# VectorE's two small SBUF copies in a recurrence, written as a maximum over an axis of one element

## What was changed

VectorE's two copies of odd rows of `hi` into the free rows of `lo` become reductions with the maximum. Their input gets a fourth axis of one element, and the reduction is over that axis, so the values written are the same. Nothing else changes.

```diff
                     for k in range(2 * T):
                         done = states0(way) + T * g + k
                         v.wait_ge(hi_ready, done + 1)
-                        nc.vector.tensor_copy(spare_of(lo[:, k % LOS], Y), odd_rows(k, 0))
-                        nc.vector.tensor_copy(spare_of(lo[:, k % LOS], X), odd_rows(k, 64))
+                        nc.vector.tensor_reduce(spare_of(lo[:, k % LOS], Y), odd_rows(k, 0).unsqueeze(3), AX.X, ALU.max)
+                        nc.vector.tensor_reduce(spare_of(lo[:, k % LOS], X), odd_rows(k, 64).unsqueeze(3), AX.X, ALU.max)
                         if not (first and k == 0):
```

## What the kernel has to compute

```python
def _L1_conv_ref(x, down_w, down_b, right_w, right_b, left_w, left_b):
    def _conv1d(x, w, b):          # K = 5 taps, 48 -> 48 channels, padding 2
        ...
    def step(w, b):
        def f(carry, inp):
            nxt = inp + _conv1d(carry, w, b)
            return (nxt, nxt)
        return f
    xs = jnp.moveaxis(x, 2, 0)
    _, d_rest = jax.lax.scan(step(down_w, down_b), d0, xs[1:])      # down
    ...                                                             # then up, right, left
```

## Baseline

| What | Value |
|---|---|
| time, median of 3 runs | 11159.24 us (11158.66 to 11163.76) |
| the profiled execution: its time, its span | 11163.16 us, 11161.6 us |
| mean granted TensorE clock | 0.961 |
| busy over the span: PE, DVE, ACT, POOL | 9281.8, 9261.1, 6486.3, 2802.6 us |
| busy from 8000 to 9000 us: PE, DVE, ACT, POOL | 830.74, 977.65, 662.90, 499.04 us |
| GpSimd sums in that stretch | 387 (one a step) |
| from 10600 us on: PE, DVE | 0.00, 174.31 us |

### Profiler output for the unedited kernel

The page is one execution under the profiler, slowest core; times in us unless marked ns, Lnnn a source line. Parts: engine busy times, 40 slices in busy tenths (PEclk is TensorE's granted clock), DMA queues, the critical chain, the costliest instruction groups (busy, mean ns, idle before and its releaser), DMA issues. The chain is left out here.

```text
span 11161.6 us, 201419 instructions
## 1 busy us (share of the span) xinstructions
PE 9281.8 (83%) x66142; PEld 8312.0 (74%) x66142; DVE 9261.1 (83%) x15547; ACT 6486.3 (58%) x11050; POOL 2802.6 (25%) x2285
## 2 busy tenths in 40 slices
PE   4999999999999999997888888888888888888200
PEld 4999999999999977776777777776777777777200
DVE  8888887777777756668999999999999999999433
ACT  3777777777777744445666555555666665555100
POOL 0000000000000000003544544444454445555100
PEclk9999999999999999999999999999999999999655
DMA  8888876666666669995555456666555546666799
GB/s 259 169 169 168 171 160 133 129 132 134 132 132 133 132 193 291 291 291 147 154 158 147 135 148 151 149 151 154 146 152 158 148 123 158 149 148 154 300 431 397
DMA packets 735870, 2003.00 MB, mean 179 GB/s; under 512 B 59952, under 2 KB 601984, under 8 KB 642016
## 3 DMA queue, kind: packets, MB, share of 16 engines
q1 hardware_dynamic: 591232, 1598.47, 56.9%
q10 hardware_dynamic: 110208, 251.95, 6.4%
q0 software_dynamic: 34304, 151.01, 5.3%
HBM read 1296.36 MB, written 704.64 MB: 179 GB/s over the span
## 5 line engine op out<-in xcount | busy, mean ns | idle before, releaser
L1560 POOL TENSOR_TENSOR lines<-hi,lo 96x512 f32<-96x512 f32 x2048 | 2653.2, 1295 | 2708.5 <-DVE lo L1510 2704.5
L1404 PE MATMUL scan_ps<-lo,scan_high 128*96 128x256 f32 x12264 | 1965.6, 295 | 881.5 <-DVE lo L1510 881.5
L1404 PEld LDWEIGHTS scan_ps<-lo,scan_high 128*96 128x96 f32 x12264 | 1480.7, 162 | 1355.9 <-DVE lo L1510 1354.9
L1504 DVE CAST lo<-hi 32x256 fp32r<-32x256 f32 x2048 | 2237.5, 1093 | 67.4 <-ACT hi L1591 3.8
L464 PE MATMUL conv_ps<-tap_low,x_high 128*128 128x432 f32 (+2 forms) x6144 | 1908.0, 311 | 0.0
L464 PE MATMUL conv_ps<-tap_high,x_low 128*128 128x432 f32 (+2 forms) x6144 | 1905.7, 310 | 0.0
L464 PE MATMUL conv_ps<-tap_high,x_high 128*128 128x432 f32 (+2 forms) x6144 | 1881.4, 306 | 13.8 <-DVE x_edge L666 7.3
L1591 ACT CAST hi<-scan_ps 96x512 fp32r<-96x512 f32 x2048 | 1193.1, 583 | 595.9 <-PE scan_ps L1404 587.4
L1581 ACT ACTIVATE scan_ps<-lines,scan_bias 96x256 f32<-96x256 f32 x1532 | 859.5, 561 | 1099.4 <-DVE scan_ps L1497 1099.1
L1510 DVE TENSOR_TENSOR lo<-scan_ps,hi 96x512 fp32r<-96x512 f32 x2048 | 1406.3, 687 | 39.9 <-PE scan_ps L1404 12.3
L1404 PE MATMUL scan_ps<-hi,scan_low 128*96 128x256 f32 x8176 | 1315.1, 282 | 0.0
(11 more groups left out here) (154 smaller groups left out, 13290.8 us busy)
## 6 DMA issues: line engine op xcount, KB each, us to landing
raw<-x SPq DMA_DIRECT2D x764, 256.0 KB, 4.9
v_blocks<-xs ACTq DMA_DIRECT2D x128, 768.0 KB, 4.5
v_in<-v_blocks SPq DMA_DIRECT2D x64, 1536.0 KB, 13.9
d_rows<-lines SPq DMA_DIRECT2D x32, 3072.0 KB, 17.2
u_cols<-lines SPq DMA_DIRECT2D x128, 768.0 KB, 12.1
r_cols<-lines SPq DMA_DIRECT2D x32, 3072.0 KB, 17.2
l_rows<-lines SPq DMA_DIRECT2D x128, 768.0 KB, 12.1
fin_x<-x_scan SPq DMA_DIRECT2D x24, 4096.0 KB, 31.0
```

The source lines that it names most:

```text
L1404: return nc.tensor.matmul(ps[:, k % SLOTS, x], taps[rows, TAPS_OF[way], at], of[rows, x_in, :, shift:shift + LQ], start=False, stop=False, ...
L1504: nc.vector.tensor_copy(spare_of(lo[:, k % LOS], Y), odd_rows(k, 0))
L1560: nc.gpsimd.tensor_tensor(to, high, low, ALU.add).then_inc(state_done, 1)
```

## A guess before measuring

VectorE was taken to set the recurrences' pace, with TensorE nearly level after the change: a step from 2.60 to 2.12 us, 0.48 us over 2048 steps, 983 us gained, giving 10180 us, range 10020 to 10420 us.

## Timing with the edit

The kernel now needs 10.2% less time.

The kernel takes 10029.49 us (median of 4 runs, 10018.03 to 10031.13) where the kernel before took 11158.95 us beside it. The ratio is 0.8985, with a 95% interval of 0.897 to 0.9001: 1129 us less. The profiled span is 10028.2 us.

What follows compares the result with a forecast made beforehand.

Steps and rivals of the forecast that it cites:

- The first copy's 1093 ns are a wait for GpSimd: VectorE's first copy in each recurrence step: held up by GpSimd's sum, not working; as a reduction 0.67 us cheaper.
- A reduction costs about 420 ns: Each replaced copy on VectorE: 256 elements at about 1 ns each and 160 ns beside, if GpSimd doesn't hold it up.
- The second copy gets dearer: VectorE's second copy in each recurrence step: 0.12 us dearer as a reduction.
- VectorE's step falls to 2.05 us: VectorE's time per step in the recurrences: from 2.60 to about 2.05 us.
- TensorE comes next, at 2.0 to 2.17 us of its own: TensorE's fifteen matmuls per recurrence step: next limit, nearly level with VectorE; with hand-overs 2.12 us, 0.48 us gained.
- One price of a step for all: All 2048 recurrence steps: one step time, 2.60 us before and 2.12 us after, without telling the recurrences apart.
- The strongest way to the other side: Reductions pay per output row or are held up: 1.1 and 0.42 us, step 0.13 us longer, 11430 us; slower: 0.04.

## Review

### Why the prediction was right, and what it mis-sized

The main cause: VectorE's copies from SBUF to SBUF that start while GpSimd's addition runs stand until it has ended, and the reductions don't. In 2030 of 2048 steps of the kernel before, the first copy ended 0.145 to 0.159 us behind the addition that it had met. The first copy took 1093 ns, of which about 0.8 us was waiting: with GpSimd's addition cut to one element and the copies left as they were, both took 0.29 us, and the kernel 9791.75 us. As a reduction over an axis of one element each takes 412 ns beside a full addition of 1294 ns. That is 0.56 us less per step on the engine that sets the pace, and over 2048 steps the kernel lost 1129 us, from 11158.95 to 10029.49 us.

- *The first copy's 1093 ns are a wait for GpSimd.* Right, and it was the core of the forecast. It had been read from one step of one timeline: the copy ended 0.15 us after GpSimd's addition, and the same copy a moment later took 0.29 us. With only the first copy turned into a reduction, the second one inherited the wait (677 ns in place of 294, again ending 0.15 us after the addition) and the kernel took 10551.79 us. The Trainium skill, SBUF — State Buffer, section "Who interferes with whom", gives the reason: VectorE and GpSimd share a pair of SBUF ports, which one instruction holds until it ends, and a reduction never takes them on this chip. The trace agrees: 412 ns with GpSimd's addition whole and 412 with it cut.
- *A reduction costs about 420 ns.* Right: 412, the same at both places. The price came from the time per element of two other instructions, about 1 ns, and 160 ns beside it; with both reductions cut to two elements each took 150 ns. The axis of one element costs nothing that can be seen.
- *The second copy gets dearer.* Right: with the second alone changed, the kernel took 11401.75 us, 245 us more than before, which is 0.12 us a step.
- *VectorE's step falls to 2.05 us.* Right: counted from start to start of its subtractions, a step took 2.60 us in the mean of the four recurrences before and 2.04 after.
- *TensorE comes next, at 2.0 to 2.17 us of its own, both engines level, with something lost in hand-overs: 2.12 us a step, 983 us gained.* This is the term that was mis-sized. TensorE's own step is 1.91 us: 784 matmuls in 100 us, 15 to a step, both with GpSimd's addition cut to one element and with both reductions cut to one element in 128. I had subtracted the matmuls' idle time, 0.43 us, from the step. But the profile counts a matmul as busy until a modelled end, which reaches into the wait, and the six on `lo` cover 0.97 us behind a wait and 0.88 back to back. The weight loads, before the change, stood still for longer, 0.66 us a step (1354.9 us over 2044 steps), and 2.60 less 0.66 is 1.94. So VectorE set the pace after the change, at 1.96 us up and left, 2.06 down and 2.15 to the right. Hand-overs cost it nothing new up, left and to the right, where it is idle for 0.06 us of a step, as before; in the recurrence down VectorE had to wait for TensorE in some 24 long steps, which cost about 14 us. The gain was 0.55 us a step, not 0.48, which is 146 us of the 150 between the forecast of 10180 us and the time.
- *One price of a step for all.* It averaged well, but VectorE's seed takes 474 ns up and left, 534 down, and 671 to the right, where it reads one element in every 32. While the copies waited for GpSimd this didn't show: a longer seed ate into the wait (the first copy took 1142 ns up, 972 to the right), and every recurrence took 2.59 to 2.60 us a step. Once nothing waited, each recurrence took its own time.
- *The strongest way to the other side, a replacement held up just the same.* It didn't happen to the reduction, but it is real: with a TensorTensor maximum of the rows with themselves the kernel took 11686.32 us. The Trainium skill, SBUF — State Buffer, section "Who interferes with whom", says that two SBUF inputs contend with a GpSimd instruction that reads SBUF, and this run agrees: 1223 ns at the first place, 425 at the second.

### What to carry to other kernels

When two equal instructions on VectorE differ in length, look at what GpSimd does in that moment: here the long one ended 0.15 us after GpSimd's in every one of 2030 steps. A slower form that needs nothing of GpSimd (412 ns against 288) can be worth more than the fast one, but only where GpSimd is at work; change every copy that can meet its instruction, or the wait just moves on to the next. And take an engine's own pace from a run in which it waits for nobody, not from busy time less idle time; weight loads show TensorE's slack better than matmuls do.

### What the runs showed of the hardware that was not expected

- A TensorScalar by 1.0 took the same as a copy to the nanosecond in the mean, at the first place, beside GpSimd's addition (1093), and at the second (294).
- The one that starts second pays. GpSimd's addition started ahead of VectorE's copy in nearly every step and took 1293 to 1298 ns in the mean in every kernel in which it was whole. In 14 steps of the kernel before, the copy started first and took 0.29 us. Then the addition took longer: 1442 and 1422 ns where it began 10 and 25 ns behind the copy, 1307 to 1339 where it began 113 ns behind. In the kernel after, where it began 9 and 19 ns behind a reduction, it took 1301 and 1304.
- Reading with a step of 32 elements cost VectorE 671 ns against 474 for 256 elements, and ScalarE 737 against 475. The two access patterns differ in their other dimensions too, so the step isn't shown to be the only cause.
- The wait had hidden this: before, the copy was released by GpSimd, whose addition starts 0.145 us behind the end of VectorE's subtraction, so 0.2 us more or less of seed changed nothing.
